# A two-layer decoder on one core: the step order of its attention over heads of 16

### What is the reference?

```python
x = _layernorm(x + _L0_attn_ref(x, ...), axis=-1)
x = _layernorm(x + _L0_xattn_ref(x, ctx_512, itok_BxS2xS_0_7, ...), axis=-1)
x = _layernorm(x + _L0_ffn_ref(x, ...), axis=-1)
x = _layernorm(x + _L1_attn_ref(x, L1_attn_Wqkv, L1_attn_Wproj, L1_attn_bproj), axis=-1)
x = _layernorm(x + _L1_xattn_ref(x, ctx_512, ctx_512, L1_xattn_Wq, ...), axis=-1)
x = _layernorm(x + _L1_ffn_ref(x, ...), axis=-1)

# _L1_attn_ref, band of width 8 on either side
attn = jnp.einsum('bhqd,bhkd->bhqk', q, k) * SCALE
attn = jnp.where(mask[None, None], attn, jnp.float32(-1000000000.0))
attn = jax.nn.softmax(attn, axis=-1)
out = jnp.einsum('bhqk,bhkd->bhqd', attn, v)
out = jnp.transpose(out, (0, 2, 1, 3)).reshape(b, n, c)
return out @ Wproj + bproj

# _L1_xattn_ref: the same without mask, k and v from ctx_512, with biases
```

### Which lines change?

TensorE, ScalarE, VectorE and GpSimd each get a list of their own. On TensorE "zt" moves from the end of step 8 (counted from a sequence's first quad) to just behind the scores of step 9, and "o" from step 9 to step 10. On ScalarE "ze" moves from step 6 to step 5, and "zt" stands in step 8. On VectorE "zn" stands in step 8 and "zt" in step 9, as before by effect, but "zt" and the projections' evacuations now stand behind the copy of the probabilities; "na", "ns", "nb" move from steps 10, 10, 12 to 11, 14, 16. The projections of the next group move from steps 0, 1, 4 to 11 of a group to steps 0 to 14. GpSimd's splits of later weights move from the starts of groups 0 and 1 to quads 3, 7, 19 and 23.

```diff
@@ -1355,7 +1355,7 @@
         return N.s["pt_odd" if n % 2 else "pt_even"], n // 2 + 1
 
     SB = (0, 1)
-    M_X_AT = (6, 7, 8, 9, 11, 12)
+    M_X_AT = (6, 7, 8, 9, 13, 14)
     TB, ZB5, EB = (2, 7), 3, 6
     ZROWS = 32
 
@@ -1367,21 +1367,50 @@
         return G * NF + f + 1
 
     def n_fills(G):
-        return [("x", (G, 0)), ("x", (G, 1)), None, None, ("k", (G, 0)), ("k", (G, 1)), ("q", (G, 0)), ("q", (G, 1)),
-                ("v", (G, 0)), ("v", (G, 1)), ("v", (G, 2)), ("v", (G, 3))]
+        at = {0: ("x", 0), 2: ("x", 1), 4: ("k", 0), 5: ("k", 1), 6: ("q", 0), 8: ("q", 1),
+              9: ("v", 0), 10: ("v", 1), 12: ("v", 2), 14: ("v", 3)}
+        return {k: (kind, (G, j)) for k, (kind, j) in at.items()}
+
+    def n_fill_of(n):
+
+        G, k = divmod(n, NQ)
+        return [n_fills(G + 1)[k]] if G + 1 < NGG and k in n_fills(G + 1) else []
+
+    def n_quad(kind, n, lag=0):
+        return [(kind, n - lag)] if 0 <= n - lag < NQUADS else []
+
+    def n_seq(kind, n, lag):
+        return [(kind, (n - lag) // 4)] if (n - lag) % 4 == 0 and 0 <= (n - lag) // 4 < NSEQS else []
+
+    N_STEPS = NQUADS + 17
 
     def n_order():
-        order = [f for f in n_fills(0) if f]
-        for n in range(NQUADS + 12):
-            G, k = divmod(n, NQ)
-            step = [("s", n), ("t", n - 2), ("pv", n - 3)]
-            step += [(kind, (n - at) // 4) for kind, at in (("ze", 6), ("zb", 7), ("zt", 8), ("o", 9), ("na", 9), ("ns", 10), ("nb", 11))
-                     if (n - at) % 4 == 0]
-            of = {"s": NQUADS, "t": NQUADS, "pv": NQUADS}
-            order += [(kind, i) for kind, i in step if 0 <= i < of.get(kind, NSEQS)]
-            if G + 1 < NGG and k < 12 and n_fills(G + 1)[k]:
-                order.append(n_fills(G + 1)[k])
-            order += n_following(n)
+
+        order = list(n_fills(0).values())
+        for n in range(N_STEPS):
+            order += n_quad("s", n) + n_seq("zt", n, 9) + n_quad("t", n, 2) + n_quad("pv", n, 3)
+            order += n_seq("zb", n, 7) + n_seq("o", n, 10) + n_fill_of(n) + n_following(n)
+        return order
+
+    def n_order_scalar():
+        order = list(n_fills(0).values())
+        for n in range(N_STEPS):
+            order += n_quad("t", n, 2) + n_quad("s", n) + n_seq("ze", n, 5) + n_seq("zt", n, 8) + n_fill_of(n) + n_following(n)
+        return order
+
+    def n_order_vector():
+
+        order = list(n_fills(0).values())
+        for n in range(N_STEPS):
+            order += n_quad("s", n) + n_seq("zn", n, 8) + n_quad("t", n, 2) + n_seq("zt", n, 9)
+            order += n_seq("nb", n, 16) + n_seq("ns", n, 14) + n_seq("na", n, 11)
+            order += n_fill_of(n - 1) + n_following(n - 1)
+        return order
+
+    def n_order_pool():
+        order = []
+        for n in range(N_STEPS):
+            order += n_quad("s", n) + n_seq("na", n, 11) + n_seq("ns", n, 14)
         return order
 
     def n_following(n):
@@ -1390,26 +1419,6 @@
         if k in M_X_AT:
             return [("mx", M_X_AT.index(k))]
         return [("mu", k - NQ)] if 0 <= k - NQ < M_EARLY else []
-
-    def n_order_vector():
-
-        order = [f for f in n_fills(0) if f]
-        late = []
-        for n in range(NQUADS + 13):
-            G, k = divmod(n, NQ)
-            steps = [("s", n)] if n < NQUADS else []
-            steps += late
-            if 0 <= n - 2 < NQUADS:
-                steps.append(("t", n - 2))
-            steps += [(kind, (n - at) // 4) for kind, at in (("na", 10), ("ns", 10), ("nb", 12))
-                      if (n - at) % 4 == 0 and 0 <= (n - at) // 4 < NSEQS]
-            late = [(kind, (n - at) // 4) for kind, at in (("zn", 7), ("zt", 8))
-                    if (n - at) % 4 == 0 and 0 <= (n - at) // 4 < NSEQS]
-            if G + 1 < NGG and k < 12 and n_fills(G + 1)[k]:
-                late.append(n_fills(G + 1)[k])
-            late += n_following(n)
-            order += steps
-        return order
 
 
 
@@ -1502,7 +1511,7 @@
                                     n_of(G).bo.unsqueeze(1).broadcast_to([P, GB, D]), ALU.add).then_inc(s["xb_ready"], 1)
 
         residual(0)
-        for kind, i in n_order():
+        for kind, i in n_order_pool():
             if kind == "ns":
                 b = i % GB
                 pool.wait_ge(s["ln_var"], i + 1)
@@ -1510,10 +1519,10 @@
                                         ALU.pow).then_inc(s["rstd_ready"], 1)
             elif kind == "na" and i % GB == GB - 1 and i + 1 < NSEQS:
                 residual(i // GB + 1)
+            elif kind == "s" and i in beside:
+                beside[i]()
             elif kind == "s" and i % NQ == 0:
                 G = i // NQ
-                if G in beside:
-                    beside[G]()
                 if NG - 1 <= G < NGG - 1:
                     context(G - NG + 1)
 
@@ -1679,7 +1688,7 @@
             nc.scalar.activation(N.PT[:, n % 2, :, :].rearrange("p a b -> p (a b)"), ps[:, TB[n % 2], :],
                                  ACT.Identity).then_inc(s["pt_odd"], 1)
 
-        for kind, i in n_order():
+        for kind, i in n_order_scalar():
             if kind == "x":
                 if i[0] > 0:
                     hi_of(kind, i, N.XT[0][:, i[1], :], s["xt_hi"])
@@ -1695,11 +1704,9 @@
                 to = (N.Kc if kind == "k" else N.Qc)[0]
                 hi_of(kind, i, to[:, ch, :], s["qk_hi"], **bias)
             elif kind == "t":
-                if i >= NQUADS - 2 and i % 2:
+                if i % 2:
                     transposed_p(i)
             elif kind == "s":
-                if i >= 2 and i % 2:
-                    transposed_p(i - 2)
                 act.wait_ge(s["s_max"], i + 1)
                 for j in range(QH):
                     last = nc.scalar.activation(N.Pr[:, i % 4, j, :], ps[:, SB[i % 2], j * S:(j + 1) * S], ACT.Exp,
@@ -1939,15 +1946,13 @@
             ffn_pool(pool)
             pool.wait_ge(stage_done, 3)
 
-            def split_a5():
-                for k in range(2):
-                    split_unit(pool, U_A5, k, cut(wA5, k * 768, 768), 768, nc.gpsimd, quarter=(2 * D, 3) if k == 0 else None)
-
-            def split_e6():
-                for k in range(2):
-                    split_unit(pool, U_E6, k, cut(slots6[0], k * RAW, RAW), RAW, nc.gpsimd)
-
-            n_pool(pool, {0: split_a5, 1: split_e6})
+            def split_a5(k):
+                split_unit(pool, U_A5, k, cut(wA5, k * 768, 768), 768, nc.gpsimd, quarter=(2 * D, 3) if k == 0 else None)
+
+            def split_e6(k):
+                split_unit(pool, U_E6, k, cut(slots6[0], k * RAW, RAW), RAW, nc.gpsimd)
+
+            n_pool(pool, {3: lambda: split_a5(0), 7: lambda: split_a5(1), 19: lambda: split_e6(0), 23: lambda: split_e6(1)})
             mix_pool(pool, M6)
 
         @block.tensor
```

### Where does the old version spend its time?

How to read it: one execution, slowest core, us unless ns; L and a number is a source line. 1 busy time by engine, 2 the same in 40 slices (tenths; PEclk the granted TensorE clock), 3 DMA queues, 4 the chain that set the end, 5 groups by cost and what they waited for, 6 DMA issues and landing times.

```text
span 1669.8 us, 28828 instructions
## 1 busy us (share of the span) xinstructions
PE 1544.2 (92%) x11176; PEld 1331.2 (80%) x11176; DVE 1010.4 (61%) x2177; ACT 693.9 (42%) x1809; POOL 180.0 (11%) x174
## 2 busy tenths in 40 slices
PE   6999999899999999899999788887778899999997
PEld 5888888689899989888888566666557798989896
DVE  6777677755545445766656666677774554444446
ACT  1444444522222222123333566677773344444443
POOL 1222222310000000020000330111110000000001
PEclk9999999999999999989999999999997899999999
DMA  6000100011101101000001965667640000000001
GB/s 203 2 14 1 39 2 1 26 37 38 31 32 37 38 17 45 19 20 14 32 0 19 128 77 72 78 85 113 80 65 14 13 26 26 26 25 13 25 13 50
DMA packets 43067, 66.52 MB, mean 40 GB/s; under 512 B 4561, under 2 KB 33489, under 8 KB 42833
## 3 DMA queue, kind: packets, MB, share of 16 engines
q1 hardware_dynamic: 42960, 65.09, 19.8%
HBM read 36.24 MB, written 2.10 MB: 23 GB/s over the span
## 4 chain that ended last, share of the span: by engine, by line
PE 78%; DVE 15%; issue 2%; ACT 2%; DMA 1%; SPq 1%; POOL 0%; DVEq 0%; POOLq 0%; ACTq 0%
PE ps L83 22%; PE ps L84 21%; PE ps L85 21%; DVE negm L1803 4%; PE ps L366 2%; PE ps L390 2%; PE ps L377 2%; PE ps L1579 1%; DVE nPT L1808 1%; PE ps L360 1%; DVE nz L1767 1%; DVE X L901 1%; PE ps L1576 1%; PE ps L1603 1%; DVE nzT_l L1813 1%
## 5 line engine op out<-in xcount | busy, mean ns | idle before, releaser
L863 DVE TENSOR_TENSOR m6hT_l<-m6h,m6hT_h 128x512 fp32r<-128x512 f32 x128 | 88.5, 692 | 189.9 <-ACT m6hT_h L768 189.7
L770 ACT ACTIVATE m2hT_h<-ps 128x512 fp32r<-128x512 f32 x128 | 76.4, 597 | 285.9 <-PE ps L85 285.9
L865 DVE SCALAR_TENSOR_TENSOR m2hT_l<-ps,m2hT_h 128x512 fp32r<-128x512 f32 x128 | 88.5, 691 | 160.5 <-ACT m2hT_h L770 160.4
L767 ACT ACTIVATE m6h<-ps,m6b 128x512 f32<-128x512 f32 x128 | 88.0, 688 | 222.5 <-PE ps L85 207.9
L1705 ACT ACTIVATE nPr<-ps,negm 128x128 f32<-128x128 f32 x512 | 145.2, 371 | 72.0 <-DVE negm L1803 71.2
L83 PE MATMUL ps<-w_h,m6hT_h 128*128 128x256 f32 x512 | 145.9, 285 | 2.4 <-DVE X L901 1.8
L85 PE MATMUL ps<-w_h,m6hT_l 128*128 128x256 f32 x512 | 146.3, 286 | 0.0
L84 PE MATMUL ps<-w_l,m6hT_h 128*128 128x256 f32 x512 | 145.8, 285 | 0.0
L1803 DVE TENSOR_REDUCE negm<-ps 128x4 f32<-128x512 f32 x128 | 87.9, 688 | 89.0 <-PE ps L1579 88.3
L85 PE MATMUL ps<-m2w_h,m2hT_l 128*128 128x256 f32 x448 | 126.8, 283 | 0.0
L84 PE MATMUL ps<-m2w_l,m2hT_h 128*128 128x256 f32 x448 | 126.7, 283 | 0.0
(11 more groups left out here) (288 smaller groups left out, 4274.6 us busy)
## 6 DMA issues: line engine op xcount, KB each, us to landing
nKm<-nKc_h SPq DMA_DIRECT2D x64, 128.0 KB, 4.6
nQs<-nQc_h SPq DMA_DIRECT2D x64, 128.0 KB, 6.0
raw<-in_w_e1i SPq DMA_DIRECT2D x9, 512.0 KB, 3.3
raw<-in_w_e1o SPq DMA_DIRECT2D x9, 512.0 KB, 3.3
raw<-in_w_e6i SPq DMA_DIRECT2D x9, 512.0 KB, 3.4
raw<-in_w_e6o SPq DMA_DIRECT2D x9, 512.0 KB, 3.4
raw<-in_w_a SPq DMA_DIRECT2D x8, 512.0 KB, 4.5
nKm<-nKc_l SPq DMA_DIRECT2D x32, 128.0 KB, 5.4
```

Of the source, the lines that this page charges most:

```text
L767: nc.scalar.activation(c.h32[:, u % 2, :], ps[:, u % 2, :], ACT.Gelu, bias=bias)
L770: nc.scalar.activation(c.hT[0][:, ch, :], ps[:, u % 2, :], ACT.Relu).then_inc(c.s["hi_ready"], 1)
L863: last = nc.vector.tensor_tensor(c.hT[1][:, ch, :], c.h32[:, u % 2, :], c.hT[0][:, ch, :].bitcast(F32), ALU.subtract)
L865: last = nc.vector.scalar_tensor_tensor(c.hT[1][:, ch, :], ps[:, u % 2, :], 0.0, c.hT[0][:, ch, :].bitcast(F32), ALU.max, ALU.subtract)
```

### How fast was the old version?

| | before |
|---|---|
| time, median of 3 runs | 1670.71 us (1670.12 to 1672.01) |
| the profiled execution, its own time | 1671.6 us |
| its span | 1669.8 us |
| mean granted TensorE clock | 0.982 |
| TensorE matmuls busy | 1544.2 us (92%) |
| VectorE busy | 1010.4 us (61%) |
| ScalarE busy | 693.9 us (42%) |
| GpSimd busy | 180.0 us (11%) |
| first to last exponential of the run of heads of 16 | 928.8 to 1256.7 us |

### Faster or slower?

Faster: a run takes 3.2% less time than it did.

| | before | after |
|---|---|---|
| time, median | 1671.03 us (4 runs, 1670.12 to 1672.01) | 1617.63 us (4 runs, 1611.72 to 1620.08) |
| ratio to before, 95% interval | | 0.9675 [0.9647, 0.9703] |
| span of the profiled execution | 1669.8 us | 1617.1 us |
| first to last exponential of the run of heads of 16 | 928.8 to 1256.7 us | 928.3 to 1201.9 us |
| mean granted TensorE clock | 0.982 | 0.978 |

What follows compares the result with a forecast made beforehand. No engine was full in the run of heads of 16; TensorE came nearest, held by waits in its own queue. Taking 60% of 46.7 us gives 28 us: 1670.7 - 28 is about 1643 us, between 1624 and 1660 us.

Steps and rivals of the forecast that it cites:

- a gain cut to 60% without a row: Run of heads of 16: only 60% of TensorE's 46.7 us of waits was counted as gained, 28 us.
- projections counted at nothing: Run of heads of 16: the rest of TensorE's idle time is projections waiting for their bank; no gain was counted for it.
- TensorE's idle time between 930 and 1257 us: Run of heads of 16: TensorE comes nearest to full, busy 265.1 of 320 us, with 54.9 us idle.
- z's second transposes and output product waited 18.8 + 13.2 us for VectorE: TensorE's queue: 18.8 us for nz ahead of the transposes, 13.2 us for nzT_l ahead of the output projection.
- 46.7 us of waits at z's chain: TensorE's queue: waits of 18.8, 13.2, 5.5 and 9.2 us for nz, nzT_l, nzr and the single z bank.
- reductions of 688 ns between scores and exponentials: VectorE, each step: a reduction of 688 ns still stands there, a reason not to count all 46.7 us.
- steps with two copies on VectorE: Run of heads of 16: these steps stay longer than TensorE's, a reason not to count all 46.7 us.
- the 14.7 us of waits ahead of the value products: TensorE's queue: 5.5 us for nzr and 9.2 us unnamed; ScalarE now drains z ahead of the next exponentials.
- The rival by which the kernel would have ended at 1678 us: ScalarE's wait for value products holds exponentials some 1.1 us in each of 32 sequences, 35 us; slower: 0.06.
- The loss of some 1 us behind the run: The tail: later norm steps perhaps lose 1 us there, while the rest of the kernel keeps its time.

### Why was the prediction wrong: a gain cut to 60% without a row, and projections counted at nothing?

The main cause of the measured gain is that TensorE no longer stands at z's chain in its in-order queue. With its second transposes and output product of z put back to where they were, and nothing else, the kernel took 1648.1 us against 1617.6 us, 30.5 us of the gain of 53.4. With ScalarE's drain of z put back too it took 1653.8 us, 36 us of the gain. The second part is the spread of the projections: with them alone put back it took 1631.7 us, 14 us, and with VectorE's place for the copy of the probabilities put back too 1636.7 us, 19 us.

Step by step:

- That the change acts on TensorE's idle time between 930 and 1257 us, and only there, was right. That idle time fell from 56.1 to 6.9 us, and the rest of the kernel kept its length within 2 us.
- That z's second transposes and output product waited 18.8 + 13.2 us for VectorE, and that putting them behind ready work frees them, was right: 0.4 us and nothing are left in the run.
- The step from 46.7 us of waits at z's chain (its transposes, its output product and the drain of its bank) to 60% of them, 28 us, failed. No row stood behind the 60%: the prediction held that reductions of 688 ns between scores and exponentials, and steps with two copies on VectorE, would take over as the limit. They didn't. VectorE's idle time ahead of those reductions was 88.1 us, in which it waited for TensorE's scores; it fell to 32.3 us, and from 930 to 1166 us VectorE is busy 202 of 236 us while TensorE is idle for 0.3 us in all. z's chain alone gave 36 us, not 28.
- That the rest of TensorE's idle time, 54.9 - 46.7 = 8.2 us, was projections that wait for their bank was right as a reading, but the sum gave it nothing, and this is the larger miss. Measured, the spread gives 14 us, and with VectorE's order 19 us. Even all of the 46.7 us would have made 1624 us, the range's lower end, and the kernel took 1617.6 us. TensorE's whole idle time would have come close, 1670.7 - 54.9 = 1616 us, but in part by luck: 49.2 us of idle time went, and the rest of the 55 us by which the stretch became shorter is busy time that fell.
- That ScalarE's drain of z ahead of the exponentials, and not behind them, saves the 14.7 us of waits ahead of the value products failed: alone it saves at most a few microseconds (1619.0 us with it put back). With TensorE's two steps put back beside it, it costs 5.6 us and 7.5 us of such waits are there. So they were for the most part made by the other stalls. Named waits of the kernel before move from one name to another when something else is put right, though the two halves of the gain, 36 and 19 us, add up in time.
- The rival by which the kernel would have ended at 1678 us, exponentials held by ScalarE's wait for the value products, didn't happen. ScalarE waits 8.2 us for them in sum, but its exponentials' idle time fell from 60.1 to 11.1 us. By the order of the steps TensorE transposes an exponential's result two steps after its scores, and that slack can take the wait up.
- The loss of some 1 us behind the run, forecast for the later norm steps, can't be told from the profile: that stretch is 415 us where it was 413.
- The later norm steps and GpSimd's later splits were never put back alone. As 36 and 19 us make 55 us against 53.4 us measured, they have room for a few microseconds at most if all gains add.

What the change didn't collect is a new stall at the run's end: from 1166 to 1202 us TensorE is idle 6.65 us and waits 6.1 us, in four waits, ahead of the transposes of x for the last feed-forward stage (L690). In the chain of waits the longest of them, 2.3 us, goes back to the DMAs that lay out the last group's queries; ScalarE waits for them by semaphore before it may copy the first of those transposes:

```profile
1170.26 8.62 DMA nQs<-nQc_h
1178.99 0.61 ACT m6XT_h L775
1179.62 0.70 DVE m6XT_l L849
1180.37 0.66 PE ps L690 x4
```

The granted clock falls right behind this stall. In pieces of 4 us of that stretch:

```profile
core 0: us, PE busy (x) PEld busy (x) DVE busy (x) ACT busy (x) POOL busy (x), PEclk, DMA share, GB/s
1174.00:1178.00 4.00, 4.00 (x42) 3.09 (x42) 3.38 (x9) 2.85 (x10) 0.69 (x2) 1.00 1.11 150
1178.00:1182.00 4.00, 1.72 (x19) 1.25 (x18) 1.40 (x3) 2.67 (x7) 2.20 (x1) 0.96 0.51 195
1182.00:1186.00 4.00, 1.99 (x16) 1.76 (x9) 2.27 (x6) 1.14 (x4) 0.00 (x0) 0.50 0.00 0
1186.00:1190.00 4.00, 3.73 (x33) 2.54 (x32) 2.53 (x5) 2.57 (x8) 0.00 (x0) 0.69 0.00 0
```

TensorE, full up to 1178 us, is busy 1.72 of the next 4 us, and then the granted clock is 0.50, the lower level of 1.2 GHz, and 0.69, a mean between the two levels, in the piece behind. That the DMAs make this stall wasn't tried in a run.

### What carries over to other kernels?

Where one engine runs an in-order list and the others have room (here VectorE and ScalarE 70% busy), the first estimate of what a reordering can give is the whole idle time of that engine in the stretch, here 54.9 us against 53.4 us gained. It is no strict bound: busy time moved by 5.8 us too. Reduce it only for a limit that a row shows, and not because other engines work often: an idle time of theirs that ends on the first engine is a result of its stall. In a software pipeline, put each step that needs another engine's answer behind work that is already ready, and give each engine its own list, so that one may lag without the others. Experiments that put one part back show whether gains add: here 36 us for z's chain and 19 us for the projections with VectorE's order make 55 us, against 53.4 us for all. A named wait isn't always a gain of its own: 14.7 us stood ahead of the value products, and the edit aimed at them was worth a few microseconds at most.

### What did the runs show of the hardware?

TensorE kept a full stream with many kinds of small work in it, busy in 235.72 of 236 us at full clock: in the chain, matmuls of 256 columns (L84, L85) follow each other every 0.12 us, though each lasts 0.28 us in the timeline. The Trainium skill ("TensorE: Matmul & The Clock Gate", "Back-to-back issue gap") gives the isolated gap of a single matmul at full clock as the columns divided by 2.4, plus 2.5 ns; worked out from that, an estimate of 109 ns for 256 columns. The trace is near it, with 0.12 us in a stream of matmuls and weight loads.

A wait that came back in TensorE's queue cost about its named time. With TensorE's second transposes and output product of z put back, the two waits are 34.6 us from 930 to 1256 us where the changed kernel has 4.2 us, and the kernel took 30.5 us more. With the projections alone put back, the waits for nz, for the copies of the projections and for the values sum to 10.8 us against 1.1 us, and the kernel took 14.1 us more.
